# A four-layer graph network on one core: node tiles kept in an order of rank, tables written tile by tile, and ScalarE in two node stages

## What was changed

The 49 tiles get a rank: ascending by the number of chunks that their edges (by destination) fill, ties in the old order, the last tile always last. Everything on the chip that is kept by tile (x, accumulators, dinv, inv, node types) now lies in the order of ranks; the tables in DRAM keep the old places, so the indices of the gathers stay as they were. A row of s_tile holds the old number of each rank; SyncE loads it into registers and issues one DMA per tile where it issued one per group. The load of x moves from the first stage into the sort, tile by tile. Products with a one-hot matrix of the ranks reorder dinv, the degrees and the node types. The inverse root of the degrees moves to a later stage. In the stage after the first convolution the second operation of each tile moves from VectorE to ScalarE; in the last stage ScalarE applies the normalization as scale and bias.

```diff
+        rank_hot = before[0:NT, 64:64 + NT]
+        NUMBER_ROW = 96
...
+        def row_values(eng, table, row, c, count, top):
+
+            n_loads_of_rows[0] += 1
+            regs = [eng.alloc_register(f"row{n_loads_of_rows[0]}_{i}") for i in range(count)]
+            eng.load(regs, table[row:row + 1, bass.ds(c, count)])
+            return [eng.snap(r, donate=True, min_val=0, max_val=top) for r in regs]
+
+        def numbers(eng, r, count, top=NT - 1):
+
+            return row_values(eng, s_tile, NUMBER_ROW, r, count, top)
...
-                load(xt[:, 0:NT - 1, :], t["x"][0:(NT - 1) * P, :].rearrange("(t p) f -> p t f", p=P))
...
-                    step(nc.vector.memset(tmp, 0.0))
-                    step(nc.vector.tensor_tensor_scan(first_chunk, n_chunks, tmp, 0.0, ALU.add, ALU.add))
-                    step(nc.vector.tensor_tensor(first_chunk, first_chunk, n_chunks, ALU.subtract))
+                    if i == 0:
+                        step(nc.vector.scalar_tensor_tensor(size_row, n_chunks, 64.0, iota_row[:, 0:NT], ALU.mult, ALU.add))
+                        step(nc.vector.memset(size_row[:, NT - 1:NT], 1.0e6))
+                    dve.wait_ge(base_p, PICKS * i + 2)
+                    if i == 0:
+                        step(nc.vector.tensor_copy(size_col[0:NT], ps[0:NT, 2048:2049]))
+                        step(nc.vector.tensor_scalar(goes_before[0:NT], size_row[0:NT], size_col[0:NT, 0:1], None, ALU.is_gt))
+                    step(nc.vector.tensor_copy(number_col[0:NT], ps[0:NT, 2049:2050]))
+                    step(nc.vector.tensor_scalar(moved[0:NT], goes_before[0:NT], number_col[0:NT, 0:1], None, ALU.mult))
+                    dve.wait_ge(base_p, PICKS * i + 3)
+                    step(nc.vector.tensor_copy(first_chunk, ps[:, 2112:2112 + NT]))
                     if i == 0:
                         step(nc.vector.scalar_tensor_tensor(start, first_chunk, float(P), bank(3, NT), ALU.mult, ALU.add))
+                        step(nc.vector.tensor_copy(rank_col[0:NT], ps[0:NT, 2051:2052]))
+                        step(nc.vector.tensor_scalar(rank_hot, iota_row[0:NT, 0:NT], rank_col[0:NT, 0:1], None, ALU.is_equal))
                     else:
                         step(nc.vector.tensor_scalar(start, first_chunk, float(P), None, ALU.mult))
-                    dve.wait_ge(base_p, 2 * i + 2)
-                    step(nc.vector.tensor_copy(first_col[0:NT], bank(4, 1, NT)))
+                    step(nc.vector.tensor_copy(first_col[0:NT], ps[0:NT, 2050:2051]))
                     step(nc.vector.tensor_scalar(tile_ge[0:NT], iota_c[0:NT], first_col[0:NT, 0:1], None, ALU.is_ge))
-                    dve.wait_ge(base_p, 2 * i + 3)
+                    dve.wait_ge(base_p, PICKS * i + 4)
                     step(nc.vector.tensor_scalar(tile_rep, ps[:, 2560:2560 + SC], -1.0, None, ALU.add))
                     step(nc.vector.tensor_copy(tile_row[0:1, :], tile_rep[0:1, :]))
-                    assert step.n == 3 + 10 * (i + 1)
+                    if i == 0:
+                        step(nc.vector.tensor_copy(s_tile[NUMBER_ROW:NUMBER_ROW + 1, 0:NT], ps[NUMBER_ROW:NUMBER_ROW + 1, 2176:2176 + NT]))
+                    assert step.n == (SIZED + 17 if i == 0 else SIZED + 27), step.n
...
+                pe.wait_ge(base_v, SIZED + 4)
+                nc.tensor.matmul(ps[0:NT, 2048:2049], size_row[0:1, :], ones[0:1, 0:1], start=True, stop=True)
+                nc.tensor.matmul(ps[0:NT, 2049:2050], n_chunks[0:1, :], ones[0:1, 0:1], start=True, stop=True).then_inc(base_p, 1)
+                pe.wait_ge(base_v, SIZED + 8)
+                nc.tensor.matmul(ps[0:NT, 2050:2051], moved[0:NT, :], ones[0:NT, 0:1], start=True, stop=True)
+                nc.tensor.matmul(ps[0:NT, 2051:2052], goes_before[0:NT, :], ones[0:NT, 0:1], start=True, stop=True)
+                nc.tensor.matmul(ps[:, 2112:2112 + NT], ones[0:NT, :], moved[0:NT, :], start=True, stop=True).then_inc(base_p, 1)
+                pe.wait_ge(base_v, SIZED + 14)
+                nc.tensor.matmul(ps[:, 2176:2176 + NT], iota_part[0:NT, 0:1].to_broadcast([NT, P]), rank_hot, start=True, stop=True)
+                tile_counts().then_inc(base_p, 1)
...
+                pe.wait_ge(base_v, SIZED + 19)
+                nc.tensor.matmul(ps[0:NT, 2049:2050], n_chunks[0:1, :], ones[0:1, 0:1], start=True, stop=True).then_inc(base_p, 1)
+                pe.wait_ge(base_v, SIZED + 21)
+                nc.tensor.matmul(ps[0:NT, 2050:2051], moved[0:NT, :], ones[0:NT, 0:1], start=True, stop=True)
+                nc.tensor.matmul(ps[:, 2112:2112 + NT], ones[0:NT, :], moved[0:NT, :], start=True, stop=True).then_inc(base_p, 1)
+                pe.wait_ge(base_v, SIZED + 25)
...
-                def body(k):
+                def keys(k):
                     for b in range(2):
                         n = 2 * k + b
                         need(sp, ranked, n - 1)
                         sp.dma_start(keys_all[:, b, :], key_d[bass.ds(n, 1), :].to_broadcast([P, 8 * EC])).then_inc(keys_in[b], 16)
-                turns(sp, TURNS, body)
+
+                def body(k):
+                    keys(k)
+                    number, = numbers(sp, k, 1, NT - 2)
+                    sp.dma_start(x_cur[:, bass.ds(D * k, D)], t["x"][bass.ds(P * number, P), :]).then_inc(x_in, 16)
+                assert TURNS == NT
+                turns(sp, NT - 1, body)
+                keys(NT - 1)
+                sp.wait_ge(x_in, 16 * (NT - 1))
...
                 def table_out(k):
                     sp.wait_ge(xw_rdy, k + 1)
-                    sp.dma_start(table_rows(t0)[:, GT * k:GT * k + GT, :], cols(acc_gcn, k)).then_inc(t0_out, 16)
-                for k in range(AHEAD):
+                    for i, number in enumerate(numbers(sp, GT * k, GT)):
+                        sp.dma_start(t0[bass.ds(P * number, P), :], acc_gcn[:, bass.ds(GC * k + D * i, D)]).then_inc(t0_out, 16)
+                with sp.Fori(0, AHEAD) as k:
                     table_out(k)
                 sp.wait_ge(lo_sb, 1)
                 sp.dma_start(d_loT[0:6 * P, :].rearrange("(j p) e -> p j e", p=P), lo_T[:, 0:6, :]).then_inc(lo_out, 16)
                 sp.dma_start(d_loT[6 * P:SC, :], lo_T[0:SC - 6 * P, 6, :]).then_inc(lo_out, 16)
-                for k in range(AHEAD, NG):
+                with sp.Fori(AHEAD, NG) as k:
                     table_out(k)
                 sp.wait_ge(lo_out, 32)
-                sp.wait_ge(t0_out, 16 * NG)
+                sp.wait_ge(t0_out, 16 * NT)
...
+                act.wait_ge(order_up, 1)
+                nc.scalar.activation(dinv_T, ps[0:NT, 3072:3072 + P], ACT.Copy).then_inc(order_T, 1)
...
+                nc.tensor.transpose(ps[0:NT, 3072:3072 + P], dinv[:, :], ident[:, :]).then_inc(order_up, 1)
+                pe.wait_ge(order_T, 1)
+                nc.tensor.matmul(ps[:, 3584:3584 + NT], dinv_T, rank_hot, start=True, stop=True).then_inc(order_up, 1)
+                pe.wait_ge(order_in, 1)
...
+                dve.wait_ge(order_up, 2)
+                nc.vector.tensor_copy(dinv[:, :], ps[:, 3584:3584 + NT]).then_inc(order_in, 1)
...
+                nc.vector.tensor_scalar(hi_sd_int, keys_sorted, -HALF, 1.0 / P, ALU.add, ALU.mult).then_inc(v_back, 1)
                 dve.wait_ge(v_back, 2)
+                nc.vector.tensor_scalar(hi_sd, hi_sd_int, float(NT - 1), None, ALU.min).then_inc(v_back, 1)
+                dve.wait_ge(v_back, 3)
+                nc.vector.scalar_tensor_tensor(keys_sorted, hi_sd, -float(P), keys_sorted, ALU.mult, ALU.add).then_inc(v_back, 1)
+                dve.wait_ge(v_back, 4)
                 nc.vector.tensor_scalar(lo_sd, keys_sorted, float(P), None, ALU.min).then_inc(v_back, 1)
...
-        h = [scratch(AT_BUF + i * GC, GC) for i in range(2)]
+        h = scratch(AT_BUF, NP)
+        assert AT_BUF + NP <= EDGES_AT
         with nc.Block() as block:
             @block.vector
             def _(dve):
-                def sums_of(k):
-                    for i in range(GT):
-                        n = GT * k + i
-                        one = nc.vector.scalar_tensor_tensor(h[k % 2][:, i * D:(i + 1) * D], acc_gcn[:, n * D:(n + 1) * D], dinv[:, n:n + 1], bias["L0_gnn_b1"],
-                                                             ALU.mult, ALU.add)
-                    one.then_inc(n1_sum, 1)
-
-                def scaled_out(k):
-                    dve.wait_ge(n1_sum, k + 1)
-                    for i in range(GT):
-                        n = GT * k + i
-                        one = nc.vector.tensor_scalar(acc_gcn[:, n * D:(n + 1) * D], h[k % 2][:, i * D:(i + 1) * D], 0.0, dinv[:, n:n + 1], ALU.max, ALU.mult)
-                    one.then_inc(n1_out, 1)
-                sums_of(0)
-                for k in range(NG):
-                    if k + 1 < NG:
-                        need(dve, n1_out, k)
-                        sums_of(k + 1)
-                    scaled_out(k)
+                for n in range(NT):
```

(135 more changed lines are left out.)

14 lines of the change are left out of this document (8 added, 6 removed).

## What the kernel has to compute

```python
x = layernorm(x + gcn(x))     # two convolutions: relu(segment_sum(norm * (h @ W)[src], dst) + b), then @ Wfc
x = layernorm(x + gat(x))     # attention over incoming edges
x = layernorm(x + hgt(x))     # attention with weights by node type and edge type
x = layernorm(x + l3(x))      # the last layer, summed over src:
    h_tilde = x @ U_w.T + U_b
    e = relu(concat([h_tilde[src], h_tilde[dst]]) @ V_w.T + V_b) + h_tilde[src] @ D_w.T + D_b + h_tilde[dst] @ E_w.T + E_b
    out = segment_sum((x @ W_w.T + W_b)[dst] * inv_sqrt[src] * inv_sqrt[dst] * e, src)
```

## Baseline

| | us |
|---|---|
| time, median of 3 (7918.04 to 7935.37) | 7933.63 |
| profiled execution | 7930.69 |
| its span | 7928.8 |
| PE busy | 5085.7 (64%) |
| DVE busy | 4570.9 (58%) |
| ACT busy | 3220.9 (41%) |
| POOL busy | 4949.0 (62%) |

### Its profile

The page is one execution under the profiler, slowest core; times in us unless marked ns, Lnnn a source line. Parts: engine busy times, 40 slices in busy tenths (PEclk is TensorE's granted clock), DMA queues, the critical chain, the costliest instruction groups (busy, mean ns, idle before and its releaser), DMA issues. The chain is left out here.

```text
span 7928.8 us, 114633 instructions
## 1 busy us (share of the span) xinstructions
PE 5085.7 (64%) x26553; PEld 3849.9 (49%) x26554; DVE 4570.9 (58%) x11882; ACT 3220.9 (41%) x7471; POOL 4949.0 (62%) x4989
## 2 busy tenths in 40 slices
PE   6777775766665666664355555875666666677774
PEld 4556564545553555543344444434555543555552
DVE  7766665555555555555455554535666656566666
ACT  0222222444443444431244444435666642555552
POOL 0677775777775777753777771027777700777774
PEclk6666557888887888876566667987777777899997
DMA  1222222222223222231666664357777732666665
GB/s 34 63 49 52 52 49 51 52 52 51 51 51 56 51 51 51 51 39 48 164 180 184 181 180 86 130 168 218 225 231 228 220 74 69 214 201 202 201 200 131
DMA packets 809342, 920.09 MB, mean 116 GB/s; under 512 B 116834, under 2 KB 646762, under 8 KB 809002
## 3 DMA queue, kind: packets, MB, share of 16 engines
q0 software_dynamic: 198144, 441.54, 22.8%
q1 hardware_dynamic: 394794, 368.51, 15.7%
q10 hardware_dynamic: 216320, 109.07, 4.7%
HBM read 724.85 MB, written 193.87 MB: 116 GB/s over the span
## 5 line engine op out<-in xcount | busy, mean ns | idle before, releaser
L732 POOL DMA_INDIRECT arena<-t,stage_idx x3328 | 3258.2, 979 | 1199.5 <-issue 992.2
L778 PE MATMUL ps<-arena 128*128 128x128 f32 (+2 forms) x8320 | 1848.6, 385 | 847.4 <-DMA arena<-t,stage_idx 707.9
L778 PEld LDWEIGHTS ps<-arena 128*128 128x128 f32 x8320 | 1616.8, 267 | 1090.5 <-issue 1001.5
L787 DVE TENSOR_TENSOR arena<-arena,ps 128x512 f32 (+2 forms) x1040 | 837.1, 805 | 1100.3 <-PE ps L778 1018.8
L688 POOL DMA_INDIRECT d_rec<-arena x784 | 782.0, 997 | 442.6 <-issue 250.1
L2422 POOL DMA_INDIRECT arena<-t,stage_idx x832 | 831.6, 1000 | 296.6 <-issue 222.7
L775 PE MATMUL ps<-int_tmp 128*128 128x256 bf16 (+2 forms) x2080 | 570.6, 365 | 627.0 <-DVE arena L787 341.8
L1622 PE MATMUL ps<-arena 128*128 x2496 | 387.1, 291 | 560.6 <-DVE arena L1848 301.8
L1163 PE MATMUL ps<-arena 128*128 128x416 f16 x3328 | 675.5, 351 | 0.0
L1101 ACT ACTIVATE arena<-arena 128x128 f16<-128x128 f16 x1664 | 662.0, 479 | 6.9
L841 POOL TENSOR_TENSOR small<-small,neg_half 128x7 f32<-128x7 f32 x35 | 58.5, 1673 | 954.3 <-DVEq L826 954.3
(11 more groups left out here) (383 smaller groups left out, 8243.4 us busy)
## 6 DMA issues: line engine op xcount, KB each, us to landing
spill<-arena ACTq DMA_DIRECT2D x208, 512.0 KB, 4.1
arena<-spill SPq DMA_DIRECT2D x208, 512.0 KB, 5.4
arena<-t,stage_idx POOLq DMA_INDIRECT x4160, 3.3
arena<-d_loT SPq DMA_DIRECT2D x208, 256.0 KB
arena<-s_loT SPq DMA_DIRECT2D x104, 512.0 KB, 4.7
arena<-key_d SPq DMA_DIRECT2D x98, 512.0 KB
t<-arena SPq DMA_DIRECT2D x98, 512.0 KB, 2.9
d_rec<-arena POOLq DMA_INDIRECT x784
```

The source lines that it names most:

```text
L732: pool.indirect_dma_start(out=rows[r][:, i, :], out_offset=None, in_=table, in_offset=bass.IndirectOffsetOnAxis(ap=stage_idx[:, 8 * r + i: ...
L778: return nc.tensor.matmul(self.banks[i // 4][:, bass.ds(self.slot[i], self.width)], weights, rows, start=False, stop=False, skip_group_che ...
L787: nc.vector.tensor_tensor(at, at, got, ALU.add).then_inc(self.added, 1)
```

## Expected

Five edge passes, paced by GpSimd's indirect gathers and fixed counts of matmuls and adds, hold most of the 7.93 ms and stay unchanged; short stages sum to -27 + 32 = +5 us, giving 7937 us, range 7908 to 7968.

## Measured

| | before | after |
|---|---|---|
| time, median (lowest to highest), us | 7932.62 (7918.04 to 7943.47), 23 runs | 7948.05 (7939.64 to 7966.94), 22 runs |
| span of the profiled execution, us | 7928.8 | 7949.1 |
| PE / DVE / ACT / POOL busy, us | 5085.7 / 4570.9 / 3220.9 / 4949.0 | 5048.9 / 4559.0 / 3253.5 / 4945.3 |

A forecast was written before the change was run, and what follows sets the result against it.

The forecast's parts named there:

- no change: Whole kernel: the time stays within 0.2% of the kernel before, forecast 7937 us; chance 0.54.
- the slower side: Whole kernel: slower by more than 0.2%; chance 0.28.
- The two terms for these stages: Stage after the first convolution some 9 us longer, first table's stage +7 us, both paced by SyncE's stores.
- elsewhere, +2 us: Rest of the kernel, outside the stages and tails priced singly: +2 us.
- The load of x no longer holds up the first stage: -14 us.: First stage: the cast waits only for the 106-node tile, the rest loads under the sort; about -14 us.
- Last stage: -13 us, with a longer tail at the end.: Last stage: two 1.1 us operations per group leave VectorE, -13 us; the output's longer tail is counted separately.
- SyncE's chain, 4.5 us per group: +9 us and +7 us.: Seven issues plus register loads, 4.5 us per group: stage after first convolution +9 us, first table's stage +7 with dinv reordering.
- A store near 1 us, the strongest way to the slower side: Dynamic issue with register loads costs 0.3 us more than taken; 49 in three stages add 40 us, to about 7975.
- Longer tails: +9 us.: Two node stages and the output end later after their arithmetic: +9 us.
- Ranking the tiles: +5 us.: Ranking adds seven chained steps and two round trips to TensorE: +5 us.
- The order itself does nothing to the edge passes.: Five edge passes: tile order changes register values, not the number of instructions, so nothing is expected from them.
- ScalarE in the stage after the first convolution: 19 us.: Stage after the first convolution: ScalarE alone would need 19 us, against VectorE's 13 and SyncE's 31.5.

## Looking back

### Why the prediction was right about the place and short in the size

I had forecast no change, 7937 us with a range of 7908 to 7968. The kernel took 7948.05 us, inside the range. The ratio is 1.0022, just outside the 0.2% that I called no change (0.54), on the slower side (0.28), and its interval, 1.0015 to 1.0028, holds both. The sum came out at +15.4 us by the medians and +20.3 by the two profiles where I had +5.

**The main cause.** Each group's table store had been one DMA with a fixed address; it became the load of seven registers and seven DMAs with addresses from them, one after the other on SyncE. In the two shortest stages with a table, SyncE then is slower than the engines that compute: the stage after the first convolution went from 27.3 to 46.4 us, the stage of the first table from 41.6 to 58.5. With only these two tables stored by group again (their tiles left in the places of the ranks, so that the gathers read other rows, as many and as long) the kernel took 7912.88 us, 0.31% under the kernel before, and the stages 20.6 and 45.7 us.

That the total fell inside the range is in part luck. The two terms for these stages were 20 us too small together. What I had called "elsewhere, +2 us" came out at about -5 us in the profiles, unforeseen, and the range left 30 us to the slower side.

**Point by point.**

- *The load of x no longer holds up the first stage: -14 us.* Right: the wait fell from 29.0 to 16.9 us and the stage by 12.6. Under the sort the load shows no cost (1066.8 us against 1072.4).
- *Last stage: -13 us, with a longer tail at the end.* Right: groups come every 6.91 us in place of 9.12, the arithmetic ends 12.2 us earlier in the stage, and the one-by-one output gives back 4.6 us.
- *SyncE's chain, 4.5 us per group: +9 us and +7 us.* This step failed in its size; the mechanism was right. A group cost 5.9 us, and the stages grew by 19.1 and 16.9. Seven groups at 1.4 us more are the 10 us between +9 and +19.1. I had taken 3.38 us for seven issues, which was measured on DMAs with fixed addresses, and 1.1 us for the registers. In the trace seven issues with register addresses are 3.9 us, since each brings register operations that lift the pitch to 0.56 us. The load of seven registers is 1.47 us and stands ahead of the issues, which take their addresses from it.
- *How the 19.1 us of the stage after the first convolution divide.* Seven fixed-address stores in place of one, put into the kernel before, added 3.1 us. The kernel after with addresses from the loop's counter, without loads, took a further 8.7; with the loads it took 7.3 more. Two corrections, both estimates: computing an address costs some 3 us that loaded addresses do not need, and the move to ScalarE saves 1 us. So the loads are nearer 10 us, and the register addresses with their loop nearer 7.
- *The first table's stage.* Part of its 16.9 us is not SyncE's: with group stores it still took 45.7 us, 4.1 more than before. There the reordering of dinv and the added key operations stand in the chain. TensorE also ran slowly for longer at the start of the stage: two batches of 14 products took 3.35 us each before they took 1.83, where it had been one (granted clock 0.79 over the stage, 0.91 before). No run divides the 4.1 us.
- *A store near 1 us, the strongest way to the slower side.* It came about in part. With its share of the load a store cost 5.9 / 7 = 0.84 us where the sum had 0.64. It set the pace in two stages and not in three: in the last stage a group came only every 6.91 us, more than the chain's 5.9.
- *Longer tails: +9 us.* Right: between the end of the arithmetic and the end of the stage the second layer's first node stage has 7.0 us in place of 3.8, the last one 9.4 in place of 4.8, and the stage of t4 grew by 1.7.
- *Ranking the tiles: +5 us.* Right: 4.7.
- *The order itself does nothing to the edge passes.* Right as far as it can be seen: with the ranks made equal to the old order and every instruction kept, the kernel took 7947.66 us, against 7948.05; the ratios to the kernel before are 1.0015 (1.0005 to 1.0025) and 1.0022 (1.0015 to 1.0028).
- *Elsewhere +2 us.* About -5 us by the profiles: the sort took 5.6 us less, the stage of t3 2.1 less, the stage of t2 1.8 more beyond its tail.
- *ScalarE in the stage after the first convolution: 19 us.* It took 14.4 us. The 0.39 us that I multiplied is the duration of one operation; they overlap, and 49 of them took 0.29 us each. It did not matter: with both operations on VectorE again the time was 7951.0 us and the stage 47.5 us, 1.1 us more, since SyncE sets it.

The Trainium skill, page "Perfetto Trace Analysis", section "DMA Optimizations", says that splitting DMAs may let a task complete sooner if the DMA engines are mostly idle. Here they were busy 42% of the stage before, and the split cost 3.1 us with fixed addresses and 19.1 with loaded ones. The same page, section "What 'DMA-bound' means", names the issuing sequencer as a limit and gives as its sign a track that is solid with DMA slices. The limit agrees, the sign does not: 49 slices of 0.34 us are 17 of the 38.8 us, and between them lie the register operations and loads, which the merged row of the timeline hides.

**What stays open.** The attention pass of the second layer took 1190.5 to 1197.1 us in the five profiled kernels with the new ordering steps, also with the ranks in the old order, and 1183.0 and 1184.1 in the two without. No run was made on it, and the sum of the five edge passes scatters by 14 us between profiles (5638 to 5652), so it can't be told whether these 6 to 14 us enter the time. The sort took 1064.6 to 1070.1 us in the five and 1072.4 and 1076.0 in the two, and no run was made on that either.

### What to carry to other kernels

Before a store is split into pieces with loaded addresses, price the issuing engine's whole chain per group (load, register operations, issues) and set it against the time in which the other engines deliver a group; where the stage is shorter than that, the stores set it, and moving arithmetic to an idle engine buys next to nothing (1 us here). The same split was nearly free in the three stages where a group takes 23 us or more (+5.0, -2.1 and +1.7 us), and in the last stage, with a group every 6.91 us, it showed only at the end (+4.6 us). A profile in which no engine and no DMA queue is busy, yet the stage is long, is a reason to list the issuing queue's instructions by source line.

### What the runs showed of the hardware

What a load of registers costs differs by engine and by count. These are rows by source line of the whole kernel after: TensorE loads eight registers in 0.59 us and VectorE two (in a few loads one) in 0.53 us at the median, while SyncE needs 0.27 us for one (48 of its 90 loads are of one register, the x tiles; 42 are of a group's six or seven).

```profile
L168 PEldq TENSOR_LOAD <-d_tile x624: 587/592/2350, 1340.0 to 6482.9; - x156
L168 DVEq TENSOR_LOAD <-d_tile x440: 520/533/2229, 1338.9 to 6485.2; - x147
L168 SPq TENSOR_LOAD <-s_tile x90: 267/282/2492, 212.9 to 7941.3; - x90
```

For seven registers SyncE took 1.47 us in most loads of five of the stages and 0.93 in some: more than twice what TensorE takes for eight. In the stage of t3 it took 2.41 us at the median, from 1.12 to 2.49. The price of a load is thus not fixed by its count; no run shows what moves it. The row of that stage:

```profile
L168 SPq TENSOR_LOAD <-s_tile x7: 1122/2407/2492, 4932.7 to 5274.5; - x7
```

The Trainium skill, page "Runtime: NRT & Kernel Launch", section "Instruction fetch mechanics", gives about 200 ns per register for such loads, from HBM; by it seven would be 1.4 us, an estimate that agrees with SyncE's 1.47 us here, though these come from the on-chip buffer. It agrees neither with SyncE's 0.93 and 2.41 us for seven nor with TensorE's 0.59 us for eight.

A DMA instruction with a register address is itself no dearer on SyncE than one with a fixed address (0.34 us in the kernel after, against 0.43 in the kernel before with seven fixed-address stores per group). What it costs more is the register operations ahead of it. From one issue to the next it is 0.56 us with a loaded register and 0.63 with an address computed from the loop's counter, against 0.47 with a fixed address.
